# Stacks of q and k filled by loads that repeat their source rows, with q/k columns feature first

**Trace summary.** One profiled execution on the slowest core, in us unless ns is written; L12 is line 12 of the kernel. 1 busy time (PEld: TensorE's weight loads), 2 busy tenths in 40 slices (PEclk: granted clock), 3 DMA queues, 4 the chain that ended last, 5 costly groups with the idle time before them and its releaser, 6 DMA issues.

```text
span 1216.0 us, 21451 instructions
## 1 busy us (share of the span) xinstructions
PE 1114.4 (92%) x6372; PEld 658.9 (54%) x6372; DVE 856.9 (70%) x1984; ACT 722.6 (59%) x991; POOL 429.2 (35%) x455
## 2 busy tenths in 40 slices
PE   1987479999999999999999999999998779999998
PEld 0875324344444444444444444544433469999998
DVE  4877578787777877877778778777773275555662
ACT  0663214666766766676667667666667555555552
POOL 7763460230212202202123022121201177777773
PEclk9999667999999999999999999999999989999999
DMA  6226381224133152251342424413302212222211
GB/s 191 79 61 207 97 174 55 91 80 131 62 97 121 63 130 93 80 139 52 104 115 67 130 84 85 133 50 106 106 27 85 77 45 86 89 81 78 78 52 40
DMA packets 95424, 113.12 MB, mean 93 GB/s; under 512 B 14289, under 2 KB 82608, under 8 KB 95376
## 3 DMA queue, kind: packets, MB, share of 16 engines
q1 hardware_dynamic: 91408, 103.08, 29.8%
q0 software_dynamic: 3968, 9.44, 2.8%
HBM read 66.07 MB, written 44.04 MB: 91 GB/s over the span
## 4 chain that ended last, share of the span: by engine, by line
PE 74%; DVE 10%; POOL 6%; issue 5%; ACT 4%; DMA 1%; ACTq 0%; SPq 0%; DVEq 0%
PE ps L1117 15%; PE ps L1086 12%; PE ps L1104 9%; PE ps L1429 8%; PE ps L1439 6%; DVE mx L963 5%; PE ps L1070 5%; POOL tok L301 5%; PE ps L1138 4%; PE ps L1050 3%; PE ps L1441 3%; PE ps L1125 2%; ACT wide L867 1%; PE ps L639 1%; PE ps L1061 1%
## 5 line engine op out<-in xcount | busy, mean ns | idle before, releaser
L963 DVE TENSOR_REDUCE mx<-ps 128x1 f32<-128x512 f32 x768 | 503.0, 687 | 146.5 <-PE ps L1086 141.9
L867 ACT ACTIVATE wide<-ps 128x1024 f32<-128x1024 f32 x384 | 381.4, 1022 | 57.1 <-PE ps L1104 55.6
L1117 PE MATMUL ps<-wide,kaug 128*32 128x512 f32 x1536 | 184.7, 598 | 1.1 <-ACT wide L867 1.1
L1086 PE MATMUL ps<-k_even,q_even 96*128 96x512 bf16 x384 | 144.4, 402 | 5.6 <-DVE mx L963 4.4
L1086 PE MATMUL ps<-wide 96*128 96x512 bf16 x384 | 137.5, 383 | 4.6 <-DVE mx L963 2.6
L767 POOL TENSOR_TENSOR rstd<-ve,half 128x2 f32<-128x2 f32 x32 | 23.8, 745 | 323.9 <-DVE ve L943 323.9
L775 POOL TENSOR_TENSOR rest<-x,part 128x512 f32<-128x512 f32 x48 | 55.6, 1158 | 229.7 <-ACT part L842 229.7
L1359 ACT ACTIVATE wide<-ps,b 128x512 f32<-128x512 f32 x96 | 66.8, 696 | 99.1 <-PE ps L1429 99.1
L1328 POOL TENSOR_TENSOR act_lo<-wide,act_hi 128x512 fp32r<-128x512 f32 x96 | 121.8, 1301 | 4.2 <-ACT act_hi L1362 4.2
L1429 PE MATMUL ps<-zc,w0c 128*128 128x512 f32 x480 | 120.7, 404 | 2.2 <-DVE zc L653 2.2
L1104 PE MATMUL ps<-wide 98*128 98x512 bf16 x384 | 113.8, 379 | 3.1 <-ACT wide L867 3.1
(11 more groups left out here) (149 smaller groups left out, 1608.8 us busy)
## 6 DMA issues: line engine op xcount, KB each, us to landing
parts_d<-part SPq DMA_DIRECT2D x48, 384.0 KB, 2.6
wide<-parts_d SPq DMA_DIRECT2D x288, 64.0 KB, 2.6
q_even<-parts_d SPq DMA_DIRECT2D x144, 64.0 KB, 2.9
k_even<-parts_d SPq DMA_DIRECT2D x144, 64.0 KB, 3.0
h_d<-h SPq DMA_DIRECT2D x16, 384.0 KB, 2.8
y_d<-z_or_y SPq DMA_DIRECT2D x16, 384.0 KB, 2.7
lnxb<-lnx_d SPq DMA_DIRECT2D x15, 383.2 KB, 4.1
lnx_d<-wide POOLq DMA_DIRECT2D x8, 384.0 KB, 11.3
```

The lines of the kernel that those rows point to most:

```text
L867: act.activation(E[:, u % 2, s % 4, :, :], ps[:, 2 * (s % 2):2 * (s % 2) + 2, :], ACT.Exp, scale=SCALE).then_inc(a_exp, 1)
L963: dve.tensor_reduce(mx[:, k % NT, k // NT:k // NT + 1], ps[:, 4 + k % 2, :], AX_X, ALU.max, negate=True).then_inc(v_mx, 1)
L1086: pe.matmul(ps[:, 4 + k % 2, :], qs[par][0:ST, h, t * P:(t + 1) * P], ks[par][0:ST, h, :], start=True, stop=True).then_inc(t_mx, 1)
L1117: last = pe.matmul(ps[32 * j:32 * j + 32, 6, :], kaug[par][:, t, 4 * (u // 2) + j, :], E[:, u % 2, j, i, :], start=(t == 0), stop=(t == NT ...
```

**Timings so far.**

| what | value |
|---|---|
| median of 3 runs | 1220.23 us (1219.26 to 1220.76) |
| profiled execution: its time / its span | 1217.68 us / 1216.0 us |
| busy share of the span: PE / DVE / ACT / POOL | 92% / 70% / 59% / 35% |
| mean granted clock of TensorE | 0.97 |
| DMA packets, bytes | 95424, 113.12 MB, mean 93 GB/s |
| hardware queue (sync engine's issues) | 91408 packets, 103.08 MB, 29.8% of 16 engines |
| stack loads | 576 of 64.0 KB: 288 into `wide`, 144 into `q_even`, 144 into `k_even`; 2.6 to 3.0 us from issue to landing |
| chain that ended last | PE 74%, DVE 10%, POOL 6%, issue 5%, ACT 4%, DMA 1% |

**Task.**

```python
h = tok_ref(x, ...)                        # embeddings, a trace memory: [16, 512, 192]
h = h + attn_ref(layernorm(h), w_qkv, w_out)
h = h + ffn_ref(layernorm(h), ...)         # 192 -> 768 -> 192, gelu

def attn_ref(x, w_qkv, w_out):             # H = 12 heads of 16 features, W = 192
    q, k, v = jnp.split(x @ w_qkv, 3, axis=2)
    q, k = q.reshape(B, S, H, 16), k.reshape(B, S, H, 16)
    score = jnp.einsum('binh,bjnh->bijn', q, k) * W ** -0.5
    weight = softmax(score, axis=2)
    out = jnp.einsum('bijn,bjnh->binh', weight, k)      # the keys are the values
    return out.reshape(B, S, W) @ w_out
```

**Modification.** The columns of the q and k weights are permuted on the host: within each group of four heads the feature index comes first and the head second, so that the 64 rows of a group are (feature, head). The four heads of a feature are then adjacent rows in DRAM and 4 KB in a row. A part that is wanted in several neighbouring places of a stack is loaded by one DMA whose source repeats (2 or 3 times): per third of the heads 8 loads in place of 12, and the semaphore counts go from 192 to 128. The key copies read the transposed keys with the new order; the second one becomes two instructions of four heads each, where one copied eight.

```diff
-QPARTS = [0, 0, 1, 0, 1, 2]
-KPARTS = [0, 1, 0, 2, 1, 0]
+QRUNS = [(2, 0, 1), (1, 1, 3), (0, 3, 6)]
+KRUNS = [(0, 0, 1), (1, 1, 2), (0, 2, 4), (1, 4, 5), (2, 5, 6)]
...
-KEY_HEADS = [(0, 4), (4, NH)]
...
             def store_part(n, r):
                 for g in range(3):
-                    wait_apart(sp, d_st[g], 192 * n, passed)
+                    wait_apart(sp, d_st[g], 128 * n, passed)
...
-                for which, parts, stack in ((0, QPARTS, qs[par]), (1, KPARTS, ks[par])):
-                    for r in range(6):
-                        if parts[r] == part_no:
+                for which, runs, stack in ((0, QRUNS, qs[par]), (1, KRUNS, ks[par])):
+                    for part, lo, hi in runs:
+                        if part == part_no:
                             rows = parts_d[part_no, which * D + 64 * g:which * D + 64 * (g + 1), :]
-                            sp.dma_start(stack[HD * r:HD * (r + 1), 4 * g:4 * g + 4, :],
-                                         rows.rearrange("(h d) t -> d h t", d=HD)).then_inc(d_st[g], 16)
+                            sp.dma_start(stack[HD * lo:HD * hi, 4 * g:4 * g + 4, :],
+                                         rows.rearrange("(o d j) t -> o d (j t)", o=1, d=HD)
+                                         .to_broadcast([hi - lo, HD, 4 * S])).then_inc(d_st[g], 16)
...
             def k_copy(n, par, c):
                 act.wait_ge(t_kt, 2 * n + c + 1)
                 wait(act, t_pv, 6 * (n - 1))
-                lo, hi = KEY_HEADS[c]
-                act.copy(kaug[par][:, :, lo:hi, 0:HD],
-                         mb[:, :].rearrange("p (t h d) -> p t h d", t=NT, h=8)[:, :, 8 - (hi - lo):8, :]).then_inc(a_kt, 1)
+                heads = mb[:, :].rearrange("p (t g d j) -> p t g j d", t=NT, g=2, j=4)
+                if c == 1:
+                    act.copy(kaug[par][:, :, 4:8, 0:HD], heads[:, :, 0, :, :])
+                act.copy(kaug[par][:, :, 8 * c:8 * c + 4, 0:HD], heads[:, :, 1, :, :]).then_inc(a_kt, 1)
...
             def max_scores(n, par, k):
...
-                    pe.wait_ge(d_st[h // 4], 192 * n + 192)
+                    pe.wait_ge(d_st[h // 4], 128 * n + 128)
...
 def layouts(...):
+    feature = np.arange(2 * D).reshape(2, 3, 4, HD).transpose(0, 1, 3, 2).reshape(2 * D)
+    w_qk = w_qkv[:, feature]
...
-        "wqk": np.stack([w_qkv[:P, :2 * D], np.concatenate([w_qkv[P:, :2 * D]] * 2)], axis=1), "wout": chunks(w_out),
+        "wqk": np.stack([w_qk[:P], np.concatenate([w_qk[P:]] * 2)], axis=1), "wout": chunks(w_out),
```

**Estimate beforehand.** The prediction took TensorE to bound the attention stage. From 1220.2 us it added 0 for the loads and +1.5 for the split key copy, giving 1221.7 us, range 1217.0 to 1227.0.

**After the run.** Change in run time: +2.5%.

The changed kernel took 1248.8 us (1248.57 to 1254.73, 4 runs) beside 1220.03 us (1219.26 to 1220.76) for the kernel before: ratio 1.0248, 95% interval 1.0217 to 1.0278. It is slower by about 29 us.

What follows compares the result with a forecast made beforehand.

Steps and rivals of the forecast that it cites:

- The bound: Attention stage: TensorE, busy 216.57 of 220 us, sets the time; loads matter only if a product waits for them.
- The step that failed: Attention stage, sync queue: stacks are loaded ahead of the sequence reading them, loads land in about 3 us; counted 0.
- The term put at 0: Stack loads on the sync queue: fewer issues and 4 KB packets leave a queue with time to spare; 0 us.
- The count of issues: Sync queue: twelve fewer load issues for each batch row save nothing, in the first fill too; 0 us.
- the second key copy's split: ScalarE, attention stage: two copies of 0.36 us replace one of 0.58; 16 waits give +2.2, counted as +1.5 us.
- The other side: Attention stage: shorter transfers stop disturbing on-chip reads, TensorE regains about 0.3 us a batch row; 1217 us; chance of faster 0.23.

**Why the prediction was wrong.**

The prediction was 1221.7 us with a range up to 1227; the kernel took 1248.8. The bound was read rightly: TensorE sets the time in the attention stage (busy 216.57 of 220 us before) and none of its waits there named a DMA. The step that failed is the next one: "a stack is loaded ahead of the sequence that reads it, and a load lands in about 3 us", so the loads have time to spare and count 0. The 3 us belonged to the old loads, and the time to spare was about half a microsecond. The term put at 0 came to about +27 us (1248.8 - 1222.17 with the loads merged and not merged).

**The main cause.** A merged load's source has the repeat as its first dimension, 2 or 3 long. Such a load is moved by two or three DMA engines in place of 16. Shown by three runs: with the merging alone undone, and everything else of the change kept, the kernel took 1222.17 us (1.001 of the kernel before, interval 1.0001 to 1.002); with the eight loads kept, but the merged ones reading 32 or 48 different rows as the first dimension of the source, 1221.97 us (1.0008, interval 0.9999 to 1.0018); with eight loads whose first dimension is 2 or 3 but whose blocks are apart, so that nothing repeats, 1251.83 us (1.0257, interval 1.024 to 1.0274), like the change. In the last one and in the change, 2 or 3 packets of 4096 bytes were in flight for 220 and 216 of 500 us; with rows of 32 and 48 it was 5. The count of packets under 512 B agrees: each single load brings 16 of them, and the three merged loads of a third bring 7 in place of 48, as 2 + 3 + 2 engines would.

The Trainium skill states this rule on the page "DMA: Bandwidth & Descriptors", in the section "Why a DMA increments its semaphore by 16 and not by 1": the number of DMA engines is the largest one up to 16 that divides the slowest dimension, other than 1, of both access patterns; its "Rules for kernel authors" name the leading zero-stride broadcast as such a case. The trace and the three runs agree: 2 or 3 packets at a time for long stretches with a first dimension of 2 or 3, and over the time in which any was in flight a mean of 8.2 with 16 and of 12.5 with 32 and 48. That the lowest-numbered engines are the ones used, as the section also says, no run here shows.

**How it reaches the end.** A 4096-byte packet took a median of 162 ns, so two at a time move 51 GB/s, and the view of the DMA engines shows some 50 GB/s with one tenth of them busy. The three merged loads of a third hold 128, 192 and 128 KB; spread over 2, 3 and 2 engines that is 64 KB each on the busiest, 576 KB for the three thirds of a batch row, an estimate of 23 us (576 x 1024 / 4096 packets x 162 ns) out of the 48.5 us of a row. It takes the three loads of a third to share their engines; the 216 us of 500 with 2 or 3 packets in flight, 21 of each 48.5, bear this out. Two costs follow. In the first fill, the first product on the stacks began 5.3 us late, the first row's stacks landed 13.74 us after the last issue and held up the sync queue, and the maxima's rows landed 13.04 us after theirs; the first scores began at 206.0 us in place of 192.1: 13.9 us. In the rows behind it, the last load of the stacks' first third was issued 3.45 us before the first product on them (median, kernel before), and its landing took 4.2 to 5.4 us in 13 of 14 such rows of the changed kernel (3.1 in the other): 16.0 us over the rest of the attention stage, about 1 us a row. Together that is 29.9 us of the 31.1 by which the spans of the two profiled executions differ (1216.0 and 1247.1).

**Where the slack was misjudged.** The prediction held a stack to be loaded ahead of the sequence that reads it, since no product waited for one. A wait that is absent says that the slack is above 0, not how large it is. The trace before shows it: in one row the stack loads were issued from 515.0 to 542.5 us, and the first product on that stack stood at 533.39, between them. Its own third, the first, was issued 3.46 us ahead of it, with loads that landed in 3.0: enough for what was there and for little more. That no wait appeared was owed to a margin of half a microsecond.

**The count of issues.** Twelve issues fewer a row were put at 0. That holds: with the loads spread over many engines, 8 a third took 1221.97 us and 12 took 1222.17.

**The key copies.** The prediction put +1.5 us on the second key copy's split. The copy grew from 0.58 to about 0.74 us. With the merging undone, the rest of the change took 1.3 us more than before (1222.17 - 1220.88), at the edge of its interval (1.0001 to 1.002). The size agrees with the forecast of that term; that it is the copies and not the columns' layout was not told apart.

**The other side.** The prediction named as its strongest rival shorter transfers that stop disturbing the engines, worth 0.3 us a row (1217 us). No row was behind the 0.3, and no run here shows such a disturbance: with larger packets and well-spread loads no gain is seen (1.0008, interval 0.9999 to 1.0018). The side that came true, slower loads, was not priced at all, though the diff showed a new first dimension in the source.

**What to carry to other kernels.**

When a change merges transfers, look at the first dimension of both access patterns before counting issues and packets: here loads on 16 DMA engines came onto 2 or 3, and the page showed it as a lower DMA share (0.29 for 0.35) with later data. Where a queue is off the path, work out its slack from the last issue to the first use and set it beside the landing time: here 3.45 us beside 3.0 before and 4.2 to 5.4 after. To check what limits a transfer, read a block of the same size with another first dimension: it keeps bytes, issues and destinations, and so tells the shape of the source from the size and number of the loads.

**What was not expected of the hardware.**

Transfers with no part in the change were held back by the narrow ones, those on 2 or 3 engines: the store of `h` (384 KB) landed after 13.4 us and the load of `lnxb` after 13.7, against 2.8 and 4.1 before, and 2.4 and 4.0 with the merging undone. The sync engine's issues were long more often: 20 of the 384 stack loads took over 0.9 us to issue, the longest 2.37, against 5 of 576 in the kernel before (longest 1.86) and 6 of 384 with eight well-spread loads (longest 1.83). Why is not shown.

Packets were quicker where fewer were in flight. In the changed kernel a 4096-byte packet took a median of 159 ns with up to 3 of them in flight, and 220 ns with ten or more. Over all packets from 300 to 800 us, the median was 162 ns, with a mean of 4.0 in flight while any was; it was 213 ns with the merging undone (mean 8.2) and 251 ns with eight loads that read 32 or 48 different rows (mean 12.5).
